# A graph attention and mixture-of-experts kernel: the stage ahead of its attention loop rebuilt, and the last stage's loads moved

## What was changed

The first round of gathers (`block_firsts`) goes away: the block of each node comes from a histogram, 13 matmuls over one-hot tables of the first edge of each block of 128, and sums over it. The end of each node's edges comes from a shift by matmul rather than by a trip through HBM. The sources are gathered straight into the staged row, which grows from 768 to 835 words; one scatter for each tile takes the place of two, and slots past the degree are marked before it. The schedule is computed from the histogram of kinds ahead of the last 15 or more pairs, not from the table read back. In the attention loop the 8 index columns of each group come by a DMA of 32 bytes a node, where ScalarE copied them from a table on the chip. The zeroing of `out` is cut into 25 pieces, one a pair; parameters come by ScalarE's queue; the first two adds to `out` move from ahead of the loop to a point inside it. In the last stage the weights of two experts are loaded ahead of it, and the tags and halved rows are double buffered, so that the rows of the next tile are halved before the adds of the tile before have landed. The last 12 pairs are written out where they were a loop.

```diff
-KINDS = GROUPS + 2
-PW = FAST + 3
+KINDS = GROUPS + 1
+RANKED = KINDS * NT
 RING = 26
-ROW = 3 * D
+WIN = 3 * D
+META = WIN + FAST
+ROW = META + 3
...
-AT_BLOCK, AT_START, AT_SORT, AT_RETURN = 3, 8, 9, 18
+AT_START, AT_MASK = 6, 10
 AT_RING = RING // 2
+RUN = 8
+RUNS = (NT - RING) // RUN
...
-            sp.dma_start(sup_i[:, :], dst_rows.rearrange("(j q) c -> j q c", q=P)[:, 0, 0].partition_broadcast(P))\
-                .then_inc(S["sup_in"], 16)
-            sp.dma_start(firstd, dst_rows.rearrange("(j q) c -> j q c", q=P)[:, :, 0]).then_inc(S["sup_in"], 16)
-            for n, w in enumerate(("Wq", "Wk", "Wv", "Wa")):
-                sp.dma_start(w_raw[:, n], a["L0_gnn_" + w].rearrange("(c p) n -> p c n", p=P)).then_inc(S["w_in"], 16)
-            for n, b in enumerate(("bq", "bk", "bv")):
-                sp.dma_start(b_col[:, n], a["L0_gnn_" + b].rearrange("(c p) -> p c", p=P)).then_inc(S["small_in"], 16)
-            sp.dma_start(aba[:, :], a["L0_gnn_ba"].partition_broadcast(P)).then_inc(S["small_in"], 16)
+            sp.dma_start(firsts_i[:, :], dst_rows.rearrange("(c p) k -> p c k", p=P)[:, :, 0]).then_inc(S["firsts_in"], 16)
...
+            for i in range(AT_RING - 1, NT // 2 - 1):
+                sp.wait_ge(ring_out[(2 * i + 2 - RING) // RUN], 16 * RUN)
+                sp.wait_ge(S["x_free"], i + 1)
+                load_x(i + 1, RING)
+                store_pair(i)
+            store_pair(NT // 2 - 1)
+
+            def load_idx(k, entry):
+                place = sp.value_load(sched[0:1, bass.ds(entry, 1)], min_val=0, max_val=NT * GROUPS - 1)
+                sp.dma_start(idx[k][:, :].bitcast(F32),
+                             sqd[bass.ds(place // GROUPS * P, P), bass.ds(place % GROUPS * SLOTS + WIN, SLOTS)])\
+                    .then_inc(idx_in[k], 16)
+
+            sp.wait_ge(S["sched_out"], 48)
+            sp.wait_ge(S["q_out"], 16 * (NT - RUNS * RUN))
+            for m in range(RUNS):
+                sp.wait_ge(ring_out[m], 16 * RUN)
+            for k in range(UNROLL):
+                load_idx(k, k + 2)
...
+                    sp.wait_ge(gathered[k], 16 * SLOTS * i + 16 * SLOTS)
+                    sp.sem_inc(S["step"], 1)
+                    load_idx(k, UNROLL * i + UNROLL + 2 + k)
                     sp.wait_ge(S["tile_q"], UNROLL * i + k + 1)
+                    sp.sem_inc(S["step"], 1)
                     load_q(k % 2, UNROLL * i + 4 + k)
...
-            pool.wait_ge(S["sup_in"], 32)
-            pool.wait_ge(S["sup_ready"], 1)
-            for t in range(NT):
-                gather(pool, rows[:, t, :], firstd, sup_bi[:, t:t + 1], last_first, S["sup_rows_in"])
             pool.wait_ge(S["block_ready"], 1)
             for t in range(NT):
                 gather(pool, rows[:, t, :], dst_rows, block_i[:, t:t + 1], last_block, S["rows_in"])
             pool.wait_ge(S["start_ready"], 1)
-            for t in range(NT):
-                gather(pool, window[:, t, 0:FAST], src_rows, start_i[:, t:t + 1], last_edge, S["window_in"])
+
+            def window(t):
+                return stg[:, t % RING, WIN:META].bitcast(I32)
+
+            for t in range(RING):
+                gather(pool, window(t), src_rows, start_i[:, t:t + 1], last_edge, S["window_in"])
             pool.wait_ge(S["place_ready"], 1)
-            pool.wait_ge(S["window_in"], 16 * NT)
+            pool.wait_ge(S["mask_ready"], 1)
+            g.memset(kv[0][:, :, 0:2 * D], 0.0).then_inc(S["kv_ready"], 1)
             for t in range(NT):
                 pool.wait_ge(S["q_ready"], t + 1)
                 pool.wait_ge(S["xn_kept"], t + 3)
-                scatter(pool, sqd, place_i[:, t:t + 1], stg[:, t % RING, :], last_row, S["q_out"])
-                if t == RING - 1:
-                    for u in range(NT):
-                        scatter(pool, sortd, place_i[:, u:u + 1], window[:, u, :], last_row, S["sort_out"])
-                        if u == 2:
-                            pool.wait_ge(S["q_out"], 16 * RING)
-                            pool.sem_inc(S["stg_open"], 1)
+                if t >= RING:
+                    pool.wait_ge(S["mask_ready"], (t - RING) // 2 + 2)
+                scatter(pool, sqd, place_i[:, t:t + 1], stg[:, t % RING, :], last_row,
+                        ring_out[t // RUN] if t < RUN * RUNS else S["q_out"])
+                m = (t - 4) // RUN
+                if t >= 4 and (t - 4) % RUN == RUN - 1 and m < RUNS:
+                    pool.wait_ge(ring_out[m], 16 * RUN)
+                    for u in range(RING + RUN * m, RING + RUN * m + RUN):
+                        gather(pool, window(u), src_rows, start_i[:, u:u + 1], last_edge, ring_out[m])
...
-            pool.wait_ge(S["zone_out"], 32)
-            pool.wait_ge(S["first_ready"], 1)
-            for b in range(2):
-                scatter_add(pool, out, rtok[b][:, 0:1], ryst[:, b, :], last_row, S["r_added"])
-                pool.wait_ge(S["r_added"], 16 * b + 16)
-
...
-                    pool_wait(pool, idx_ready[k], i + 1)
+                    pool_wait(pool, idx_in[k], 16 * i + 16)
...
+            pool.wait_ge(S["zone_out"], 16)
+            pool.wait_ge(S["blank_out"], 16 * (NT // 2))
+            pool_wait(pool, S["r_y_ready"], 2 * idle + 2)
+            for b in range(2):
+                scatter_add(pool, out, rtok[b][:, 0:1], ryst[:, b, :], last_row, S["r_added"])
+                pool.wait_ge(S["r_added"], 16 * b + 16)
...
+            pe.wait_ge(S["dve_pre"], 1)
+            for c in range(BLOCKS):
+                ins = mm(ps_g[:, 0:NT], ones_low[:, c, :], ones_high[:, c, :], start=(c == 0), stop=(c == BLOCKS - 1))
+            ins.then_inc(S["pe_pre"], 1)
+            pe.wait_ge(S["dve_pre"], 2)
+            mm(ps_g[:, 64:64 + NT], below[:, :], hist[:, 0, :], start=True, stop=True)
+            mm(ps_g[:, 128:128 + NT], ones[:, :], hist[:, 0, :], start=True, stop=True).then_inc(S["pe_pre"], 1)
...
-            act.wait_ge(S["ffn_const"], 5)
-            act.dma_start(out.rearrange("(t p) f -> p t f", p=P), bcast(zrows[:, 0:D].unsqueeze(1), [P, NT, D]))\
-                .then_inc(S["zone_out"], 16)
+            for n, w in enumerate(("Wq", "Wk", "Wv", "Wa")):
...
+                    act.dma_start(out[bass.ds(2 * P * i, 2 * P), :].rearrange("(b p) f -> p b f", p=P),
+                                  bcast(zrows[:, 0:D].unsqueeze(1), [P, 2, D])).then_inc(S["blank_out"], 16)
...
+            act.dma_start(tab3[:, :, :], sqd[:, META:ROW].rearrange("(t p) w -> p t w", p=P)).then_inc(S["tab_in"], 16)
...
-                    act.wait_ge(gathered[k], 16 * SLOTS * i + 16 * SLOTS)
-                    stage(k, UNROLL * i + UNROLL + 2 + k)
...
+            def load_weights(e):
+                for w, name in ((w1, "L0_ffn_W1"), (w2, "L0_ffn_W2")):
+                    act.dma_start(w[:, e], a[name][e].rearrange("(c p) n -> p c n", p=P)).then_inc(w_of[e % 2], 16)
+
+            act.wait_ge(S["kv_done"], 1)
+            load_weights(0)
+            load_weights(1)
...
+            dve.wait_ge(S["firsts_in"], 16)
+            v.tensor_copy(first_f[:, 0, :], firsts_i[:, :])
+            link(ts(fhi_i[:, :], firsts_i[:, :], P.bit_length() - 1, None, ALU.logical_shift_right))
+            link(v.tensor_copy(first_f[:, 1, :], fhi_i[:, :]))
+            link(stt(first_f[:, 2, :], first_f[:, 1, :], -float(P), first_f[:, 0, :], ALU.mult, ALU.add))
+            tt(ones_low, bcast(first_f[:, 2, :].unsqueeze(2), [P, BLOCKS, P]), bcast(col_f[:, :].unsqueeze(1), [P, BLOCKS, P]),
+               ALU.is_equal)
+            tt(ones_high, bcast(first_f[:, 1, :].unsqueeze(2), [P, BLOCKS, NT]),
+               bcast(col_f[:, 0:NT].unsqueeze(1), [P, BLOCKS, NT]), ALU.is_equal).then_inc(S["dve_pre"], 1)
+            dve.wait_ge(S["pe_pre"], 1)
+            v.tensor_copy(hist[:, 0, :], ps_g[:, 0:NT]).then_inc(S["dve_pre"], 1)
+            dve.wait_ge(S["pe_pre"], 2)
+            link(v.tensor_copy(hist[:, 1, :], ps_g[:, 128:128 + NT]))
+            link(v.tensor_tensor_scan(hist[:, 2, :], ones[:, 0:NT], hist[:, 1, :], 0.0, ALU.mult, ALU.add))
+            link(tt(hist[:, 2, :], hist[:, 2, :], hist[:, 1, :], ALU.subtract))
+            link(tt(hist[:, 2, :], hist[:, 2, :], ps_g[:, 64:64 + NT], ALU.add))
+            link(ts(blocks[:, 0, 0:NT], hist[:, 2, :], -1.0, 0.0, ALU.add, ALU.max))
+            v.tensor_copy(block_i[:, :], blocks[:, 0, 0:NT]).then_inc(S["block_ready"], 1)
...
+            def fill_window(window, empty, tiles, some):
+
+                link(tt(empty, bcast(slot_f[:, :].unsqueeze(1), [P, some, FAST]),
+                        bcast(meta[:, tiles, 1:2], [P, some, FAST]), ALU.is_ge))
+                stt(window.bitcast(I32), empty, SKIP, window.bitcast(I32), ALU.mult, ALU.add).then_inc(S["mask_ready"], 1)
+
...
+            project(AT_START, AT_MASK)
+            dve.wait_ge(S["window_in"], 16 * RING)
+            v.tensor_copy(stg[:, :, META:ROW], meta[:, 0:RING, :])
```

(156 more changed lines are left out.)

348 lines of the change are left out of this document (136 added, 212 removed).

## The computation

```python
xn = _layernorm(x)
k, q, v = xn @ Wk.T + bk, xn @ Wq.T + bq, xn @ Wv.T + bv      # 8 heads of 32; k, v then times rel_att, rel_msg
score = sum(q[dst] * k[src]) * rel_pri / sqrt(32)             # per edge and head
attn = segment_softmax(score, dst)
x = x + (segment_sum(v[src] * attn, dst) @ Wa.T + ba) * alpha + xn * (1 - alpha) + mix(xn)
g = _layernorm(x)
for e in range(8):                                             # weights of the two best experts, 0 for the others
    x = x + w[:, e] * (gelu(g @ W1[e] + b1[e]) @ W2[e] + b2[e])
```

## Where the time went without the edit

| | us |
|---|---|
| median of 3 runs | 3545.43 (3542.72 to 3546.49) |
| the profiled execution | 3549.18 |
| its span | 3547.2 |
| POOL busy | 2340.5 (66%) |
| DVE busy | 2584.6 (73%) |
| PE busy | 2641.0 (74%) |
| start of the first gather of the attention loop | 520.85 |

### Its profile

How to read it: one execution, slowest core, us unless ns; L and a number is a source line. 1 busy time by engine, 2 the same in 40 slices (tenths; PEclk the granted TensorE clock), 3 DMA queues, 4 the chain that set the end, 5 groups by cost and what they waited for, 6 DMA issues and landing times.

```text
span 3547.2 us, 54159 instructions
## 1 busy us (share of the span) xinstructions
PE 2641.0 (74%) x10954; PEld 2064.3 (58%) x10955; DVE 2584.6 (73%) x6083; ACT 1234.5 (35%) x2995; POOL 2340.5 (66%) x2284
## 2 busy tenths in 40 slices
PE   3536627888888887877877877888877787877676
PEld 2324416666666666666666666666666666666565
DVE  3656658888888888888888888888888888863111
ACT  1212113444443344433434333343433344443111
POOL 6557327777777777777777777777777777741111
PEclk9868868989989999999999999998999999898888
DMA  9255527777777777777777777777777777745532
GB/s 150 89 46 189 180 77 232 231 239 242 245 246 238 238 223 224 231 242 238 217 231 215 239 229 243 218 236 220 232 239 231 239 212 224 219 129 136 155 75 48
DMA packets 390182, 708.63 MB, mean 200 GB/s; under 512 B 95110, under 2 KB 245314, under 8 KB 390026
## 3 DMA queue, kind: packets, MB, share of 16 engines
q0 software_dynamic: 173952, 468.04, 45.6%
q1 hardware_dynamic: 198058, 214.83, 19.3%
q10 hardware_dynamic: 18144, 25.46, 2.4%
HBM read 687.70 MB, written 75.12 MB: 215 GB/s over the span
## 4 chain that ended last, share of the span: by engine, by line
POOL 29%; issue 28%; DMA 15%; DVE 11%; PE 6%; DVEq 3%; POOLq 1%; SPq 0%; ACT 0%; ACTq 0%
POOL kv L391 23%; DMA kv<-kv_table,idx 8%; DMA out<-yst,slot_tok 2%; POOL out L400 2%; POOL routed_rows L396 2%; PE ps_y L997 2%; DMA routed_rows<-xrow,rowi 2%; DVEq L1506 1%; POOL sorted_nodes L396 1%; DVE prod L1467 1%; PE ps_sum L853 1%; DMA out<-ryst,rtok 1%; DVE wv L1492 1%; DMA xs<-routed_rows 1%; PE ps_out L889 1%
## 5 line engine op out<-in xcount | busy, mean ns | idle before, releaser
L391 POOL DMA_INDIRECT kv<-kv_table,idx x1760 | 1763.7, 1002 | 536.9 <-issue 514.9
L853 PE MATMUL ps_sum<-wv,ident 128*128 128x264 f32 x3536 | 1011.4, 448 | 491.6 <-DVE wv L1492 491.6
L853 PEld LDWEIGHTS ps_sum<-wv,ident 128*128 128x128 f32 x3536 | 770.1, 223 | 717.5 <-DVE wv L1492 563.1
L1467 DVE TENSOR_TENSOR prod<-kv,q_ps 128x2048 f32<-128x2048 f32 x220 | 502.4, 2284 | 311.5 <-DMA kv<-kv_table,idx 299.0
L1492 DVE TENSOR_TENSOR wv<-kv,soft_ps 128x1056 f32<-128x1056 f32 x442 | 550.1, 1245 | 0.0
L1471 DVE TENSOR_REDUCE ex<-prod 128x64 f32<-128x2048 f32 x220 | 501.9, 2281 | 14.9 <-DVE rmine L1585 13.0
L889 PE MATMUL ps_out<-rw,rhid 128*128 128x256 f32 x1904 | 462.1, 398 | 0.0
L882 PE MATMUL ps_hid<-rxst,rw 128*128 128x256 f32 x1888 | 426.9, 379 | 0.0
L889 PEld LDWEIGHTS ps_out<-rw,rhid 128*128 128x128 f32 x1904 | 365.5, 197 | 88.8 <-issue 39.9
L882 PEld LDWEIGHTS ps_hid<-rxst,rw 128*128 128x128 f32 x1888 | 354.1, 190 | 45.7
L1036 ACT COPY m_tab<-nmax 128x8 f32 x220 | 43.4, 197 | 768.7 <-DVE corr L1486 760.3
(11 more groups left out here) (369 smaller groups left out, 3527.7 us busy)
## 6 DMA issues: line engine op xcount, KB each, us to landing
rw<-L_ffn_W SPq DMA_DIRECT2D x120, 1024.0 KB, 7.8
qst<-sorted_rows SPq DMA_DIRECT2D x222, 128.0 KB
kv<-kv_table,idx POOLq DMA_INDIRECT x1760
w<-L_ffn_W ACTq DMA_DIRECT2D x16, 1024.0 KB, 7.6
fx<-sorted_rows SPq DMA_DIRECT2D x60, 256.0 KB
rxs<-routed_rows SPq DMA_DIRECT2D x60, 256.0 KB, 4.1
kv_table<-kvst SPq DMA_DIRECT2D x50, 256.0 KB, 2.1
out<-zrows ACTq DMA_DIRECT2D x1, 6400.0 KB, 53.0
```

Source lines behind the costliest of these rows:

```text
L391: pool.indirect_dma_start(out=dst_ap, out_offset=None, in_=table, in_offset=bass.IndirectOffsetOnAxis(ap=idx_ap, axis=0), bounds_check=bou ...
L853: ins = mm(ps_sum[k % 2][:, 0:SW], ident[:, :], wv[:, s * SW:(s + 1) * SW], start=(s == 0), stop=(s == SLOTS - 1))
L1467: return tt(prod[:, :].rearrange("p (s f) -> p s f", s=SLOTS), kv[k][:, :, 0:D], bcast(q, [P, SLOTS, D]), ALU.mult)
```

## Measured

Change in run time: -5.8%.

| | before | after |
|---|---|---|
| median, us | 3544.07 (4 runs, 3537.78 to 3546.49) | 3336.97 (4 runs, 3336.47 to 3338.0) |
| ratio to before | | 0.9419 (95% interval 0.9402 to 0.9435) |
| profiled execution / its span, us | 3549.18 / 3547.2 | 3337.45 / 3335.7 |
| first gather of the attention loop, us | 520.8 | 384.2 |
| last gather of the loop, us | 3145.0 | 3016.1 |

A forecast was written before the change was run, and what follows sets the result against it. It took VectorE's projection to pace the front, GpSimd's queue the loop, and TensorE's own work the last stage; 3545 - 80 + 10 - 55 - 7 = 3413 us, range 3360 to 3475.

The forecast's parts named there:

- That the change makes the kernel faster: Whole kernel: predicted 3413 us against 3545, with chances faster 0.95, same 0.02, slower 0.03.
- 80 us saved: Front, ahead of the attention loop: first gather near 440 us where it was at 520.85, 80 us saved.
- 12 us a pair: Front: a pair takes about 12 us on its chain of small steps, so 25 pairs make 300 us.
- the 440 us forecast: Front: the attention loop should start near 440 us, after pairs, side work, mixing, clearing and table read back.
- Not all of GpSimd's 131 us is gained: Front: two of five gather rounds go, about 131 us of GpSimd's queue, but VectorE's projection then sets the pace.
- The zeroing holds the first pairs back: Start: zeroing out kept DMA engines at 0.97; spread out, it lets pairs start some 25 us earlier.
- I count nothing for the index loads: Attention loop: index loads have most of a pass of slack and move few bytes, so nothing is counted.
- 10 us lost: Attention loop: the two adds taken from ahead of the loop return inside it, costing 10 us.
- The way in which it might have ended slower: Attention loop: index DMA delays each of 220 groups by 0.7 us, 154 us back, 3567 us; slower 0.03.
- 62 us: Last stage: 55 us saved at 5 us a tile over 11 tiles, and 7 more from weights loaded early.
- TensorE's own work of 16 to 17 us remains: Last stage: with rows a tile ahead, a 22 us tile shrinks to TensorE's 16 to 17 us, saving 5.
- the 7 us put on the early weights: Last stage: weights loaded early save 7 us beyond the 55 saved on the tiles.

## Review

### Why the forecast was right in direction and too small

**Main cause of the outcome: two chains were cut.** Of the 211.5 us between the profiled spans, 136.6 come ahead of the attention loop (its first gather starts at 384.2 us, it was 520.8) and 81.0 in the last stage (200.8 us, it was 281.8); the loop gives back 7.7. In the front VectorE no longer stands still for GpSimd's rounds of indirect DMAs and for trips through HBM: four waits of 18.6, 21.4, 19.0 and 18.8 us lay between its first and last pair of tiles, 77.8 us in all, and that stretch became 78.1 us shorter. Three of the four were brought back one at a time, with 49.9, 32.5 and 28.9 us more on the clock (below). The fourth, 21.4 us for `end_i`, which waited on a store to HBM of 26.3 us and its load back, no run put back; it is known from the trace before alone. In the last stage the halving, the loading and the turning of the next rows no longer stand behind the adds to `out`: with only that order put back the kernel took 3409.89 us, 72.9 more.

**That the change makes the kernel faster: right.** 3336.97 us against 3544.07.

**The front, "80 us saved": wrong, it was 136.6.** The start came out right as a number: the pairs were forecast 25 us earlier, and the first store came 26.8 earlier (not for the reason given, as told below). The step that failed is the pace of the pairs. I took 12 us a pair as VectorE's own pace and so 300 us for 25 pairs, plus 45 of side work, 345 in all; from the start of the first pair (35.0 us) to the last pair's store (344.3) it took 309.3, side work and all. Of the 24 gaps between the stores of successive pairs, 22 are 10.4 us on average, and 10.0 toward the end; the two long ones, 53.4 and 17.4, hold the side work, some 50 us. None of VectorE's waits in there is longer than 2.1 us. In the kernel before, the pace was already nearly that: the stretch was 378.4 us, of which 77.8 were the four waits and some 45 side work (what the gaps of 25.6, 44.8 and 47.1 us between stores hold beyond a plain pair and the waits), which leaves 10.6 us a pair. My 12 us left only 90 us for both together. The list of VectorE's waits over that stretch names them in three lines (DMA `stg<-x` 39.8 us in 4 times, DMA `end_i` 21.4, DMA `rows` 18.6), and the forecast did not use it. The second, smaller part is the stretch from the last store to the loop, put at 60 us and measured at 39.9 (71.6 before). Before, it held the schedule and the table of indices, computed from 449.8 to 471.6 us, and the two adds to `out`: from the end of the clearing of `acc` to the first gather were 22.0 us, and 11.2 after. The two parts, 35.7 and 20.1 us, are the 56 us by which the loop starts sooner than the 440 us forecast. That split of the second part is read from the two traces; no run put either piece back.

**"Not all of GpSimd's 131 us is gained": right in kind, and it hid the point.** The rounds' length is not what counts, but what waits on their end. With a round of 50 gathers (65.5 us of GpSimd) put back ahead of the gathers that read each node's block, the kernel took 3386.89 us, 49.9 more, and VectorE had one new wait of 42.9. With the second round of 50 scatters put back, and SP's wait for it ahead of a load of x, it took 3369.49, 32.5 more, with one wait of 27.9. With no round put back at all, only the ring of 26 staged tiles given back as a whole instead of by runs of eight, it took 3365.86, 28.9 more, with one wait of 26.0. So a coarse hand-over, without any added work, costs nearly as much as that scatter round.

**"The zeroing holds the first pairs back": partly right.** That the 25 us forecast for it met 26.8 is in part luck, since the zeroing is the smaller share of them. With the parameters issued by SP again the first store came 3.4 us later; with `out` zeroed by one 6.4 MB store too, another 9.3 later. The other 14.1 of the 26.8 us were not reached: that store landed in 21.8 us there and in 53.0 in the kernel before, and the last parameter load landed in 3.4 us there and in 16.5 before. What slowed both is most likely the round of gathers from the small block table, which only the kernel before has: in the first 60 us the packets of GpSimd's gathers took 39.6% of the DMA engines' time there and 10.5% in that run, for 977 and 940 packets. No run has that round alone, so this is argued, not shown. On the first step, the parameters, the Trainium skill, DMA: Bandwidth & Descriptors, section Issuing engines are not separate DMA queues, says that starting DMAs from several engines saves only the time to initiate them. The trace agrees: the 16 issues moved take SP some 8.4 us, and the first store came 3.4 us later.

**The loop, "I count nothing for the index loads" and "10 us lost" for the two adds: right, as far as can be told.** The loop is 7.7 us longer with both, and its length differs by up to 6 us between profiles anyhow. GpSimd's wait list has 0.9 us for the index loads and 2.4 us for the landing between the two adds:

```profile
POOL out L417 <- DMA out<-ryst,rtok: 2.4, 1, 2.4
POOL kv L408 <- DMA idx<-sorted_rows: 0.9, 3, 0.3
```

The way in which it might have ended slower, 0.7 us a group for the index DMA, did not come about.

**The last stage, "62 us": right mechanism, too small; it was 81.0.** The chain was read rightly: both adds, then the halving, the loading and the transpose of the next rows. The term that was mis-sized is "TensorE's own work of 16 to 17 us remains", the new length of a tile taken from the busy time of the old one; it measured 14.25. TensorE was busy 16.6 us of 22 at a granted clock of 0.84; once nothing holds it up it is busy all the time at 1.00, and a tile takes 14.25 us. The chain that ended last in the kernel after shows it, 32 matmuls in 6.91 us each time:

```profile
3171.30 6.91 PE ps_y L1038 x32
3178.21 6.91 PE ps_h L1029 x32
3185.55 6.91 PE ps_y L1038 x32
3192.46 6.91 PE ps_h L1029 x32
```

That is 216 ns a matmul, and 2 x 6.91 + 0.43 of turning is the tile. Over the whole stretch from the first add to the last, TensorE was busy 166.5 us at a mean granted clock of 0.87 before and 143.7 us at 1.00 after, and 166.5 x 0.87 is 144.9. With the old order back, and the same matmuls, it was 166.3 us at 0.88 and a tile took 22 us, so it was the idle time that held the clock down and not the work. The Trainium skill, TensorE: Matmul & The Clock Gate, What's actually happening, says that "the default state is throttled, and activity releases the throttle"; these runs agree, 0.87 and 0.88 with gaps and 1.00 without. For the 7 us put on the early weights there is no run of their own: 8.1 us are left for them and all else in the stage when the halving's 72.9 are taken from 81.0.

### What to carry to other kernels

Before estimating what a stage's pace will be once a neighbour is out of its way, list its own waits over that stretch and take them off, and its side work too: the pace is what is left (10.6 us a pair here), not the period seen. Where one engine feeds a ring, look at how coarsely the ring is given back; here that alone was worth 29 us of 3337 with no work removed. And where TensorE idles in a chain and the granted clock of that stretch is below 1, its busy time holds the lowered clock; if the change takes the idle time away, scale it by the granted clock before it goes into a sum (16.6 x 0.84 = 13.9 for the one tile, beside 14.25 measured).

### What was not expected of the hardware

- One 6.4 MB store over `out` took 53.0 us to land in the kernel before, beside the block table's traffic, and 21.8 us in a kernel without that table (that the table's traffic is the cause is not shown).
- 220 index loads of 128 pieces of 32 bytes each, added beside a loop in which the DMA engines are 0.77 busy (600 to 2900 us), stand in GpSimd's list of waits with 0.9 us in all.
